# Cross-attention and quantized FFN layer on 8 cores: one transfer for the seventh down tile, hidden maxima over two chunks, and another order of the engines' work

## What was changed

The seventh down tile (`j = 6`) is read in one transfer, gets a pad column like tiles 0 to 5, and has one maximum over 2753 columns in place of two over 1376 and one that joins them. The largest hidden magnitudes are taken over two chunks at a time: three reductions (1024, 1024 and 704 columns) in place of six. Gate/up tiles 8 and 9 share one reduction, as 6 and 7 already do. The rest is order: each engine's program has the same work, with some places exchanged. On VectorE the maximum of tile 3 stands ahead of the attention output, gate 0 behind tiles 8 and 9, gate 1 behind tile 12 (before: 14), `hidden(0)` behind tile 14 (before: 13), `hidden(1)` ahead of tile 17. On ScalarE the square of the second norm stands behind tiles 1 to 3 and `copy_first` ahead of down tile 5 (before: behind tile 6). The new functions `empty_a`, `add_row_term`, `make_col_term`, `square`, `round_q`, `empty_q` of ScalarE, `attention_out`, `normalise`, `normalise_max`, `quant_scale` of VectorE and `turn_q` of TensorE hold the lines that stood in the program in their place before.

```diff
+        h_groups = [(0, 2), (2, 4), (4, NCH)]
-        h_max = sb("h_max", [P, NCH], F32)
+        h_max = sb("h_max", [P, len(h_groups)], F32)
...
-        d_half_in = [sem(f"d_half_in{n}") for n in range(2)]
...
                 sp.wait_ge(up_mm, last_chunk_in(j * DP + I) + 1)
                 src = wd_d[j * P:(j + 1) * P, :]
-                if j < LAST - 1:
+                if j < LAST:
                     sp.dma_start(d_stage[j], src).then_inc(d_in[j], 16)
-                elif j < LAST:
-                    for n in range(2):
-                        cols = slice(n * I // 2, (n + 1) * I // 2)
-                        sp.dma_start(d_stage[j][:, cols], src[:, cols]).then_inc(d_half_in[n], 16)
                 else:
...
-            for k in range(4):
-                finish_ctx(k)
+            finish_ctx(0)
             round_w(0)
-            for k in range(4, KS):
-                finish_ctx(k)
+            finish_ctx(1)
+            finish_ctx(2)
+            finish_ctx(3)
+            finish_ctx(4)
+            finish_ctx(5)
             round_w(1)
+            finish_ctx(6)
+            finish_ctx(7)
             round_w(2)
             round_w(3)
             round_w(4)
...
-            weigh_silu(0)
             round_w(9)
             round_w(10)
             round_w(11)
             round_w(12)
+            weigh_silu(0)
             round_w(13)
             round_w(14)
+            weigh_silu(1)
             round_w(15)
-            weigh_silu(1)
             round_w(16)
             round_w(17)
             round_w(18)
             round_w(19)
+            weigh_silu(2)
+            round_w(20)
             set_d_pad(0)
             set_d_pad(1)
             set_d_pad(2)
             set_d_pad(3)
-            weigh_silu(2)
+            round_w(21)
             set_d_pad(4)
-            round_w(20)
-            round_w(21)
             weigh_silu(3)
             round_d(0, 0)
+            weigh_silu(4)
             round_d(0, 1)
-            weigh_silu(4)
             weigh_silu(5)
             round_d(1, 0)
             round_d(1, 1)
             round_h(0)
-            set_d_pad(5)
             round_d(2, 0)
             round_d(2, 1)
+            set_d_pad(5)
+            set_d_pad(6)
             round_d(3, 0)
             round_d(3, 1)
             round_d(4, 0)
...
             round_ctx(0)
-            empty(("a",), aT.rearrange("p (b e) t -> p b e t", e=2), DB, dt=U8, bias=-CENTRE)
+            empty_a()
             round_ctx(1)
-            act.wait_ge(row_filled, 1)
-            nc.scalar.activation(row_term[:, :], row_ps[:, 0:1], ACT.Copy, scale=cst[:, 8:9]).then_inc(row_read, 1)
-            act.wait_ge(row_read, 1)
-            nc.scalar.activation(x_t[:, :], x_t[:, :], ACT.Identity, bias=row_term[:, 0:1]).then_inc(row_added, 1)
-            for k in range(2, 6):
-                round_ctx(k)
+            round_ctx(2)
+            round_ctx(3)
+            round_ctx(4)
+            add_row_term()
+            round_ctx(5)
+            round_ctx(6)
+            round_ctx(7)
             empty_w(0)
-            for k in range(6, KS):
-                round_ctx(k)
-
-            act.wait_ge(attn_mm, 1)
-            nc.scalar.activation(col_term, gu_flat, ACT.Identity, bias=cst[:, 7:8], scale=cst[:, 5:6]).then_inc(col_made, 1)
-            act.wait_ge(ln2_mean, 1)
-            nc.scalar.activation(squares, x_t[:, :], ACT.Square, bias=less_mean2[:, 0:1],
-                                 accum_out=norm2[:, 0:1]).then_inc(ln2_squared, 1)
-            act.wait_ge(ln2_squared, 1)
-            nc.scalar.activation(norm2[:, 1:2], norm2[:, 0:1], ACT.Sqrt, bias=cst[:, 9:10],
-                                 scale=(1.0 + RMS_EPS) / D).then_inc(ln2_root, 1)
-            for i in range(1, W_BEFORE_Q):
-                empty_w(i)
-            act.wait_ge(q_coef, 1)
-            nc.scalar.activation(q_int, yw[:, :], ACT.Copy, scale=q_scale[:, 0:1]).then_inc(q_rounded, 1)
-            empty(("q",), qT[:, :, :].rearrange("p (b e) t -> p b e t", e=2), DB)
-            for i in range(W_BEFORE_Q, PER):
-                empty_w(i)
+            empty_w(1)
+            make_col_term()
+            empty_w(2)
             read_gate_rows(0)
+            empty_w(3)
+            square()
+            round_q()
+            empty_q()
+            read_up_rows(0)
             empty_w(4)
+            read_gate_rows(1)
             empty_w(5)
-            silu(0)
-            read_up_rows(0)
             empty_w(6)
-            read_gate_rows(1)
             empty_w(7)
             empty_w(8)
+            empty_w(9)
+            silu(0)
             read_up_rows(1)
-            empty_w(9)
             empty_w(10)
+            empty_w(11)
             read_gate_rows(2)
-            empty_w(11)
-            read_up_rows(2)
             silu(1)
             empty_w(12)
             empty_w(13)
+            read_up_rows(2)
             empty_w(14)
             empty_w(15)
             read_gate_rows(3)
+            empty_w(16)
+            empty_w(17)
             silu(2)
-            empty_w(16)
+            empty_w(18)
             read_up_rows(3)
-            empty_w(17)
+            empty_w(19)
             read_gate_rows(4)
-            empty_w(18)
             silu(3)
-            empty_w(19)
+            empty_w(20)
             read_up_rows(4)
-            empty_w(20)
+            silu(4)
             empty_w(21)
-            silu(4)
             read_gate_rows(5)
             read_up_rows(5)
             silu(5)
@@ -589,19 +608,19 @@
             empty_d(1, 1)
             empty_q2(0)
             empty_q2(1)
+            read_d_rows(0)
             empty_d(2, 0)
             empty_d(2, 1)
-            read_d_rows(0)
             empty_d(3, 0)
             empty_d(3, 1)
-            read_d_rows(1)
             empty_d(4, 0)
             empty_d(4, 1)
+            copy_first()
             empty_d(5, 0)
             empty_d(5, 1)
+            read_d_rows(1)
             empty_d(6, 0)
             empty_d(6, 1)
-            copy_first()
             empty_last(1)
             empty_last(2)
             read_d_rows(2)
...
-            def hidden_max(c):
-                dve.wait_ge(h_made, c + 1)
-                nc.vector.tensor_reduce(h_max[:, c:c + 1], h[:, c * BANK:c * BANK + chunk_cols(c)], AX_X, ALU.max,
+            def hidden_max(n):
+                c0, c1 = h_groups[n]
+                dve.wait_ge(h_made, c1)
+                nc.vector.tensor_reduce(h_max[:, n:n + 1], h[:, c0 * BANK:min(c1 * BANK, I)], AX_X, ALU.max,
                                         apply_absolute_value=True).then_inc(h_maxed, 1)
 
...
-            for i in range(3):
-                weights(i)
...
+            def attention_out():
...
+            weights(0)
+            weights(1)
+            weights(2)
+            weights(3)
+            attention_out()
+            weights(4)
+            normalise()
+            normalise_max()
+            quant_scale()
             weights(5)
             weights_pair(6)
+            weights_pair(8)
             gate(0)
-            weights(8)
-            weights(9)
             weights(10)
             weights(11)
             weights(12)
+            gate(1)
             weights(13)
+            weights(14)
             hidden(0)
-            hidden_max(0)
-            weights(14)
-            gate(1)
             weights(15)
             weights(16)
+            hidden(1)
+            weights(17)
             gate(2)
-            weights(17)
-            hidden(1)
-            hidden_max(1)
             weights(18)
             weights(19)
             gate(3)
             weights(20)
             weights_last()
+            hidden_max(0)
             hidden(2)
-            hidden_max(2)
             d_max(0)
             d_invert(0)
+            gate(4)
             hidden(3)
-            hidden_max(3)
-            gate(4)
             d_max(1)
             d_invert(1)
             gate(5)
             hidden(4)
-            hidden_max(4)
+            hidden_max(1)
             hidden(5)
-            hidden_max(5)
+            hidden_max(2)
             hidden_scale()
             d_max(2)
             d_invert(2)
@@ -832,8 +860,8 @@
             d_invert(4)
             d_max(5)
             d_invert(5)
-            d_max_parts(LAST - 1, d_half_in, d_halves)
-            d_invert(LAST - 1)
+            d_max(6)
+            d_invert(6)
             d_max_parts(LAST, d_last_in, d_quarters)
             d_invert(LAST)
             round_last(0, 0)
...
-            for k in range(4):
-                attend(k)
+            attend(0)
             turn_w(0)
-            for k in range(4, KS):
-                attend(k)
-            for i in range(1, W_BEFORE_Q):
-                turn_w(i)
-            turn(("q",), P, (q_rounded, 1, q_int.bitcast(F16), D // 2))
-            for i in range(W_BEFORE_Q, PER):
-                turn_w(i)
-
+            attend(1)
+            attend(2)
```

(110 more changed lines are left out.)

## What the kernel has to compute

```python
# _layernorm(x, eps=1e-5): (x - mean) / sqrt(var + eps)
def xattn(x1, x2, x1_scale, x1_zp, x2_scale, x2_zp):
    def fake_quant(x, s, z):
        return (clip(round(x / s + z), 0, 255) - z) * s
    return matmul(fake_quant(x1, x1_scale, x1_zp), fake_quant(x2, x2_scale, x2_zp))

def ffn(x, rmsnorm_weight, Wg, Wu, Wd):      # Wg, Wu [2752, 1024], Wd [1024, 2752]
    def quant(x):                            # activations by token, weights by row
        s = maximum(max(abs(x), axis=-1, keepdims=True) / 127, 1e-8)
        return clip(round(x / s), -127, 127), s
    x = x * rsqrt(mean(x * x, -1, keepdims=True) + 1e-6) * rmsnorm_weight
    q, s = quant(x); gq, sg = quant(Wg); uq, su = quant(Wu)
    h = silu(q @ gq.T * s * sg.T) * (q @ uq.T * s * su.T)
    q2, s2 = quant(h); dq, sd = quant(Wd)
    return q2 @ dq.T * s2 * sd.T

x = x + xattn(_layernorm(x), ctx, ...)
x = x + ffn(_layernorm(x), ...)
```

## The kernel as it stood

| | before |
|---|---|
| median of 3 runs | 137.9 us (137.89 to 138.04) |
| profiled execution, its own time | 137.86 us |
| span of the slowest core (5) in it | 136.2 us (all cores: 134.6 to 136.2) |
| VectorE (DVE) busy | 104.5 us, 77% |
| ScalarE (ACT) busy | 94.2 us, 69% |
| GpSimd (POOL) busy | 88.9 us, 65% |
| TensorE (PE) matmul busy | 81.8 us, 60% |
| DMA | 39.21 MB, mean 288 GB/s |
| chain that ended last | DVE 47%, DMA 15%, PE 13%, issue 11%, POOL 5% |

### Profiler output for the unedited kernel

The page is one execution under the profiler, slowest core; times in us unless marked ns, Lnnn a source line. Parts: engine busy times, 40 slices in busy tenths (PEclk is TensorE's granted clock), DMA queues, the critical chain, the costliest instruction groups (busy, mean ns, idle before and its releaser), DMA issues.

```text
span 136.2 us, 2258 instructions; the slowest of 8 cores (134.6 to 136.2 us)
## 1 busy us (share of the span) xinstructions
PE 81.8 (60%) x651; PEld 53.7 (39%) x651; DVE 104.5 (77%) x125; ACT 94.2 (69%) x87; POOL 88.9 (65%) x96
## 2 busy tenths in 40 slices
PE   1401666847103399447959577496883358987870
PEld 1301222213001355225744334345443258986770
DVE  1162700737998998999999899999898999999871
ACT  4306986743495583998985999374956999199950
POOL 4000559379164566999986895887974978887070
PEclk9999999658655558965899999658999655899997
DMA  3799999999999999999999999999999999930013
GB/s 17 211 318 325 322 354 334 334 320 356 346 342 332 349 349 325 346 325 349 358 334 337 351 334 265 218 401 341 320 332 346 327 348 331 328 125 5 0 40 119
DMA packets 6220, 39.21 MB, mean 288 GB/s; under 512 B 832, under 2 KB 1088, under 8 KB 2240
## 3 DMA queue, kind: packets, MB, share of 16 engines
q1 hardware_dynamic: 6208, 39.07, 86.6%
HBM read 38.54 MB, written 0.52 MB: 287 GB/s over the span
## 4 chain that ended last, share of the span: by engine, by line
DVE 47%; DMA 15%; PE 13%; issue 11%; POOL 5%; SPq 3%; ACT 2%; DVEq 1%; POOLq 0%; ACTq 0%
DVE w_amax L656 22%; DMA w_words<-ctx 15%; DVE d_amax L739 11%; DVE d_part L746 3%; PE gu L936 3%; PE y_acc L936 3%; PE tp L858 2%; DVE h L677 2%; PE row_ps L894 2%; PE gu L955 2%; SPq L284 2%; POOL w_int L349 2%; DVE w_slots L778 1%; PE gu L915 1%; POOL g_buf L356 1%
## 5 line engine op out<-in xcount | busy, mean ns | idle before, releaser
L439 ACT ACTIVATE w_words<-tp 128x2048 bf16<-128x2048 int8 x21 | 38.7, 1877 | 7.4 <-PE tp L858 7.4
L656 DVE TENSOR_REDUCE w_amax<-w_slots 128x2 f32<-128x2050 f32 x12 | 27.4, 2287 | 12.9 <-DMA w_slots<-w_gate_up 12.9
L349 POOL TENSOR_SCALAR w_int<-w_slots,w_inv 128x1024 int8<-128x1024 f32 x24 | 27.4, 1158 | 6.5 <-DVE w_inv L659 6.2
L858 PE MATMUL tp<-ident,w_int 128*128 128x128 f16 x172 | 17.5, 240 | 20.2 <-POOL w_int L349 20.1
L858 PEld LDWEIGHTS tp<-ident,w_int 128*128 128x128 f16 x172 | 12.3, 106 | 26.6 <-issue 25.1
L363 POOL TENSOR_SCALAR w_slots<-w_words,d_inv 128x1536 int8<-128x1536 f32 (+1 forms) x14 | 19.6, 1411 | 3.1 <-DVE d_inv L754 3.1
L439 ACT ACTIVATE wdT<-tp 128x1536 bf16<-128x1536 int8 (+2 forms) x15 | 18.8, 1342 | 2.9 <-PE tp L858 2.9
L333 POOL TENSOR_SCALAR wdT<-wdT 128x1024 bf16<-128x1024 uint8 x8 | 8.3, 1043 | 16.9 <-ACT wdT L462 16.6
L739 DVE TENSOR_REDUCE d_amax<-w_words 128x1 f32<-128x2753 f32 x6 | 18.1, 3017 | 0.0
L349 POOL TENSOR_SCALAR w_int<-wdT,w_inv 128x1024 int8<-128x1024 f32 x10 | 11.1, 1118 | 6.0 <-DVE w_inv L659 4.8
L858 PE MATMUL tp<-ident,w_slots 128*128 128x128 f16 (+1 forms) x99 | 9.3, 242 | 6.8 <-POOL w_slots L363 4.6
(11 more groups left out here) (107 smaller groups left out, 128.4 us busy)
## 6 DMA issues: line engine op xcount, KB each, us to landing
w_slots<-w_gate_up SPq DMA_DIRECT2D x12, 1024.0 KB, 20.4
w_words<-w_down SPq DMA_DIRECT2D x6, 1376.0 KB, 17.2
wdT<-w_gate_up SPq DMA_DIRECT2D x5, 1024.0 KB, 20.5
w_words<-ctx SPq DMA_DIRECT2D x4, 1024.0 KB, 15.0
w_words<-w_gate_up SPq DMA_DIRECT2D x4, 1024.0 KB, 25.2
w_words<-w_down SPq DMA_DIRECT2D x2, 688.0 KB, 15.8
w_words<-w_down SPq DMA_DIRECT2D x4, 344.0 KB, 16.7
x_t<-x SPq DMA_DIRECT2D x1, 512.0 KB, 5.7
```

What stands on the lines that cost most here:

```text
L349: pool.tensor_scalar(w_int[0:rows(i), i % WQ, n * D:(n + 1) * D], w_floats(i)[:, n * D:(n + 1) * D], w_inv[0:rows(i), i, n:n + 1], Q_MAX7, ...
L439: nc.scalar.activation(dst, turned(n, blocks, width, dt), ACT.Copy, bias=bias).then_inc(tp_emptied, 1)
L656: nc.vector.tensor_reduce(w_amax[0:rows(i), i, :], with_pads, AX_X, ALU.max, apply_absolute_value=True).then_inc(w_maxed, 1)
L858: last = nc.tensor.transpose(tp[0:cols, n % TPS, b * P:b * P + part], words[:, at:at + cols], ident16[0:part, 0:part])
```

## Expected

VectorE was taken to bound the kernel from the attention output on, with ScalarE second at the end. Savings of 1.7 us, about 1.3 us reaching ScalarE's end, less some tenths for order, gave 1.2 us gain: 136.7 us, range 135.9 to 138.0.

## On the chip

The kernel now needs 0.74% more time.

The kernel became slower: 138.76 us (median of 7 runs, 138.53 to 139.7) against 138.04 us before (median of 7 runs). The ratio of after to before is 1.0074, with a 95% interval of 1.005 to 1.0098. The prediction was 136.7 us with a chance of 0.11 for slower.

A forecast was written before the change was run, and what follows sets the result against it.

The forecast's parts named there:

- seventh down tile: Down tile j = 6 on VectorE, start to start: from 3.61 us to its neighbour's 3.23 us, saving 0.35 us.
- ScalarE's copy of the first 512 output columns: End of the kernel: the copy leaves the last stretch of ScalarE's run; no size of its own given.
- VectorE's savings: Second weight pair, longer hidden maxima and seventh down tile: 1.7 us in sum, all on the engine taken as bounding.
- second pair of weight maxima: Gate/up tiles 8 and 9 on VectorE: one reduction and one reciprocal less, saving about 0.25 us.
- longer hidden maxima: Hidden maxima on VectorE: three of about 1.1, 1.3 and 1.0 us replace five and a short one of 4.5 us, saving 1.1 us.
- the first two: Savings of the second weight pair and the hidden maxima: they move the hidden scale and ScalarE's end forward about 1.3 us.
- ScalarE's last copies: Second limit at the end: six down-tile copies without a gap, 7.55 us, moving forward only with the hidden scale.
- The order up to q: Around the attention output: the wait for tile 3 ahead of it, with the earlier gate 1, may cost some tenths.
- strongest way to slower: VectorE waits at the attention output for tile 3 and at gate 1 for TensorE, over 2 us together, ending at 138.5 us.

## Afterwards

### Why the prediction was wrong

**The main cause of the measured outcome is a collision of VectorE and GpSimd 10 us before the end, and the prediction did not have it.** It counted it as a help that ScalarE's copy of the first 512 output columns leaves the end of ScalarE's work. GpSimd waits for that copy with two operations of two inputs each (row factors, residual). With the copy earlier they run beside VectorE's three roundings of the last down tile. The roundings went from 1.91 to 3.06 us on each of the eight cores, on the path that sets the end. In the kernel before, moving the copy alone cost 0.43% (0.18 to 0.69%), 138.66 us against 137.95 us; in the kernel after, moving it back alone took the ratio from 1.0074 to 1.0007 and the mean span of the cores from 136.28 to 135.50 us. That 0.78 us is as large as the whole measured loss (0.7 us). Holding back GpSimd's two operations and nothing else brought the roundings back to 1.91 us, so it is GpSimd's presence, and not ScalarE's or TensorE's order or the single transfer of the seventh tile.

How it goes is read from the starts and durations of one core after the change. GpSimd's product of 1.26 us begins at 126.48 us and ends at 127.75 us; the first rounding begins at 127.41 us and takes 1.02 us (0.89 us alone). GpSimd's addition is noted at 127.89 us and takes 1.66 us (1.27 us alone), of which the first 0.54 us pass until that rounding ends, at 128.43 us. The second rounding starts at 128.35 us and ends at 129.97 us, 0.42 us after the addition's end (0.61 us alone). This fits that each waits until the other is done, with 0.15 to 0.2 us of each instruction passing during its wait (an estimate: 0.34 of 1.02 us, 0.54 of 1.66 us and 1.20 of 1.62 us are spent waiting, and what is left is shorter by that much than the instruction alone). The Trainium skill, page "SBUF — State Buffer", section "Who interferes with whom", states that VectorE and GpSimd share one pair of ports as an exclusive lock, that `tensor_scalar` can take it in a two-port mode, and that `tensor_tensor` with both inputs in SBUF contends with GpSimd's reads. The trace agrees on both: the rounding (1.62 for 0.61 us) and, where GpSimd's work stood later, VectorE's addition of two SBUF inputs (1.34 for 0.43 us), while the copy out of PSUM beside GpSimd's work kept its 1.48 us.

**The loss at the end is smaller than the 1.15 us of the roundings.** With the copy moved alone in the kernel before, the last addition of VectorE ended 7.19 us after the start of the first rounding, where it was 6.04 us: the whole 1.15 us. But what follows it, the last stores, took less: 2.39 us on the mean of the cores, where it was 3.19 us (2.97 us in the kernel after). Counted from the first rounding to the end of the span the loss is 0.35 us with the copy moved alone and 0.94 us in the kernel after, of which 0.47 us come back with the copy; these are single executions, and the mean spans say 0.55 and 0.78 us. With the copy early GpSimd's output columns are ready 2.2 us after the start of the first rounding, and 4.7 to 5.4 us after it before; that this is why the last stores end sooner is argued, not shown. The place that the copy had before was not free of the collision either: there GpSimd's operations ran beside VectorE's additions, one of which took 1.12 to 1.27 us in place of 0.43 us on four of the eight cores. It cost nothing, since the other four cores waited 0.8 us for TensorE at that place: the last addition ended 6.04 to 6.06 us after the first rounding's start on all eight.

**VectorE's savings were sized right.** The prediction gave 0.25 us for the second pair of weight maxima, 1.1, 1.3 and 1.0 us for the longer hidden maxima, and 0.35 us for the seventh down tile. Measured are 0.27 us, 1.13, 1.12 and 0.99 us, and 0.39 us.

**That all that VectorE saves ahead of the hidden scale (the scale over all hidden columns) counts at the end was the second step that failed, and it is the largest part of the miss.** The prediction took VectorE as the bound from the attention output on because it never waited over half a microsecond. Of 1.7 us of savings it counted the first two, 1.35 us, in full, and left the seventh down tile out of the end, since ScalarE's last copies move forward only with the hidden scale. But an engine without idle time only shows that the others were not later; it doesn't show by how much they were earlier. Gate/up tile 20 landed at 86.05 us on the mean of the cores before, and its maximum began at 87.79 us: 1.7 us of room. With the moved copy and the order of the attention stretch both put back, and only the savings and the order of the middle left, VectorE was 1.63 us ahead at tile 18, and tile 20 landed no earlier than before (86.45 us). In that kernel VectorE's waits of over 0.25 us between the maximum of tile 5 and the scale of the hidden rows sum to 1.5 us on the mean of the cores, against 0.11 us before: 0.32 us for TensorE ahead of the second gate (up to 0.97 us), 0.57 us for transfers (up to 1.47 us on one core) and 0.60 us ahead of the fifth gate (0.51 to 0.91 us on all eight). That is about what the savings come to there, 0.25 and 1.1 us.

Most of the 1.63 us was moreover work put off, the maxima of chunks 0 and 1. From tile 20 to the hidden scale the stretch is 0.81 us longer than before (17.30 to 18.11 us): three maxima of 3.25 us together stand where four of about 2.9 us stood (an estimate from the starts on core 5), and the wait ahead of the fifth gate does the rest. So 1.63 us of lead became 0.23 us at the hidden scale. Behind it the shorter seventh down tile brings the first rounding of the last tile 0.3 us nearer (21.13 to 20.81 us after the hidden scale), but ScalarE's last copies end 24.79 us after it before and 24.92 us then, and VectorE's last columns, which need them, start at 26.15 and 26.22 us: nothing of the 0.35 us arrives, and here the prediction had the limit right. In all 0.34 us of mean span were left of 1.35 us, and the time was 1.0002 of before (0.996 to 1.0044).

**The order up to q (attention output, second norm and the rounding of the activations) was sized "some tenths" and cost 1.0 us where it acts**, from the maximum of tile 2 to that of tile 5 (15.36 to 16.40 us); 0.3 us more stood already at tile 2, ahead of it. The attention output now stands behind the maximum of tile 3, and the chain of small operations behind the norm has nothing between its links. The wait for tile 3 came on six cores, 0.45 us on the mean, where the attention output had waited 0.35 us for TensorE before. The rest are three operations, on every core: a reciprocal that starts 0.51 us behind the maximum of tile 3 (0.10 us before), an addition of 2.03 us (1.34 to 2.03 us before, 1.82 us on the mean) and a product of 128x1 of 0.59 us (0.16 us before). On core 5, before:

```profile
33.94 1.70 DVE L713 SCALAR_TENSOR_TENSOR x_t<-x_t,h 128x1024 f32<-128x1024 f32 x1 [0.18 <-DVE x_t L709]
...
43.70 0.16 DVE L729 TENSOR_TENSOR norm<-norm 128x1 f32<-128x1 f32 x1
```

After:

```profile
35.31 0.17 DVE L678 RECIPROCAL w_inv<-w_amax 128x2 f32<-128x2 f32 x1 [0.51 <-DVE w_amax L675]
36.95 2.03 DVE L731 SCALAR_TENSOR_TENSOR x_t<-x_t,h 128x1024 f32<-128x1024 f32 x1 [0.17 <-DVE x_t L727]
44.55 0.59 DVE L751 TENSOR_TENSOR norm<-norm 128x1 f32<-128x1 f32 x1
```

Roundings of GpSimd run beside the addition and beside the product, which ends with the last of them (45.14 and 45.13 us). That these two are the same kind of collision is argued, not shown. Beside the late reciprocal none runs: the last one ended 0.4 us or more before it starts. What was run is the stretch as a whole: put back, it gave 1.67 us at tile 5 (0.3 us of that from an earlier landing) and 0.29 us of mean span, 0.31 us with the copy put back as well. Of the 1.67 us, 0.92 us were left at tile 14: five of the eight cores now waited 0.73 to 0.99 us for TensorE ahead of the second gate, 0.58 us on the mean. From there to the last addition the lead kept its size, 0.86 us, in the profiled execution; why less of it shows over all executions stays open.

**The sum, then.** From the kernel after to the kernel before there are three steps of mean span: 0.78 us for the moved copy, 0.31 us for the order up to q, and 0.34 us the other way for all else, which make the 0.75 us between the two (136.28 and 135.53 us) by construction. With the order up to q put back first the two are 0.29 and 0.80 us. The forecast was 1.2 us of gain, 1.35 us less 0.15 us for the order, and with 0.75 us of loss it is 1.95 us off: 1.0 us for savings that did not reach the end, 0.78 us for the collision, and 0.16 us for the order up to q. The prediction's "strongest way to slower" named waits for tile 3 and for TensorE at the second gate (gate 1), of over 2 us together. In the kernel after, tile 3 cost 0.45 us and the second gate next to nothing (65.81 to 66.05 us on core 5 between reciprocal and gate); with the attention stretch put back the second gate did cost its 0.58 us. Both waits exist, at under half the size, and they are not what made the kernel slower.

What stays open: what holds the reciprocal back by 0.51 us behind tile 3, and which of the small moves in the middle costs the wait ahead of the fifth gate. Neither was run by itself.

### What to carry to other kernels

When an operation moves earlier, list what it releases and which engine then runs beside what: here a copy on one engine freed two elementwise operations of a second, which stood in the way of a third on the critical path, and 0.57 us of ScalarE's work done earlier cost 1.15 us on VectorE. An engine that is always busy is the bound only as far as the next in line is behind; read when the inputs of its late operations landed before counting a saving in full, and ask of each saving whether it lies ahead of or behind the next wait. Tell work that is gone from work that is put off: a lead of 1.63 us that was for the most part two maxima not yet taken became 0.23 us once they were.

### What the runs showed of the hardware

- A rounding of 768 columns from fp32 to int8 on VectorE took 0.61 us alone and 1.62 us beside a GpSimd addition of 512 columns, which itself took 1.66 in place of 1.27 us. An addition of 256 columns on VectorE, both inputs in SBUF, took 0.43 us alone and up to 1.51 us beside GpSimd (in the kernel with the hidden maximum moved).
- The maxima of VectorE did not change beside GpSimd's work: 3.02 us for 2753 columns with GpSimd's roundings running beside them, before and after.
- The time of this kernel spreads from 137.14 to 138.99 us over the executions of the kernel before, while an effect within one trace, such as the roundings, repeats to 0.01 us on all eight cores.
